# Two banks for layer 2, ScalarE subtracts the mean, and new queue orders in a two-layer graph attention kernel

## The chip, the cores and the metric

The kernel runs on one core of one Trainium2 chip. The metric is the device time of one launch, in microseconds (us). Three runs of the kernel before gave 389.94, 391.28 and 391.70 us, so its median is 391.28 us.

## The reference

There are 64 graphs of 128 nodes, each node with 256 features. The block normalises each node's features, runs two layers of graph attention over the normalised features and adds the input back:

```
h   = relu((x - mean(x)) / sqrt(var(x) + 1e-5))
mask = (adj > 0) | identity
layer 1 (4 heads of 128 features), per graph and head:
  xl   = h @ W1;  e[s,d] = leaky_relu(xl[s].a_src + xl[d].a_dst)   where mask, else -1e9
  attn = softmax over s;   out[d] = sum_s attn[s,d] xl[s] + b1;    h1 = elu(out)
layer 2 (1 head of 256 features): the same with W2, a_src2, a_dst2, b2
result = x + layer 2
```

## The kernel before, in words

One graph is one tile: 128 partitions are its 128 nodes. Four graphs make a group; the input x, the adjacency matrix, the transposed mask, the scale of the normalisation and one small step of layer 2 are made per group. Everything else is done graph by graph.

The stages of one graph b, with the line in the kernel before and the engine (DVE is VectorE, ACT is ScalarE, POOL is GpSimd, PE is TensorE, SP is the queue that issues DMAs):

- DVE takes the statistics (`stats` L616, `mean_var` L647). POOL subtracts the mean from the 128x256 tile (`hn` L280). POOL makes 1/sqrt(var+eps) once per group (`rstd` L257, L261).
- PE transposes `hn` into PSUM (`p_hT` L462). ACT takes relu of it as the high part of a split number (`hT_hi` L387), DVE makes the low part (`hT_lo` L573). PE multiplies by W1 in eight matmuls with the high part (L454) and four with the low part (L516). DVE scales the product by `rstd` into `xl` (L677).
- SP writes the four source scores of `xl` to DRAM (L164) and reads them back broadcast over all partitions (`arow` L189). POOL adds the mask (`zpre` L289, 128x512), ACT adds the destination score with a leaky relu (`z` L340, four instructions), DVE takes the negated maximum (`minus_top` L581), ACT takes exp with its sum (`e` L379, four instructions), DVE the reciprocal (`rden` L668), POOL the product (`prob` L322). PE transposes it (`p_turn` L496), ACT copies it out (`probT` L396).
- PE makes the four heads' outputs (`p_o1` L538). ACT takes the exp of elu (`elu_exp` L366), DVE makes `h1T` (L653) and `h1T_hi` (L661), POOL `h1T_lo` (L308). PE multiplies by W2 (eight matmuls L528, four L469), DVE adds the bias: `xl2` (L639).
- Once per group POOL splits the four graphs' source scores of layer 2 (L265 to L271), PE transposes them (L443), ACT copies them out (`rows2` L371).
- Layer 2 of a graph: PE writes the scores (two matmuls L507, L508), ACT makes `z2` (L404), DVE `minus_top2` (L587), ACT `e2` (L358), PE transposes `e2` ("turn2", L479), DVE copies it out (`e2T` L567), PE multiplies by `xl2` ("o2", L487), DVE adds x (`result` L691), SP stores it (L184).

All PSUM results of layer 2 lie in one bank, `p_o2`: scores in columns 0 to 127, turn2 in 128 to 255, o2 in 256 to 511. The transposed source scores (`p_rows2`) have a part of another bank, `p_mask`.

Each engine runs a function `body(t)` for t = -9 to 110. In a turn t the engine goes through its stages in an order written out by hand, and each stage has its own distance: `b = t - 20` means that the stage treats graph t-20 in turn t. So an engine's instructions are in a fixed order, and semaphores hold an instruction until its inputs are there and its buffer is free. The order in a turn before is, with the distance:

- PE: rows2 transpose; L454 (21); hT (20); L469 (29); turn2 (36); o2 (37); prob transpose (26); scores (34); L516 (21); L528 (28); p_o1 (26).
- ACT: z (25); e2 (36); elu_exp (27); rows2; e (25); hT_hi (20); probT (26); z2 (34).
- POOL: hn (24); zpre (29); split of the source scores; h1T_lo (33); rstd; prob (30).
- DVE: e2T (37); hT_lo (21); minus_top (25); minus_top2 (35); neg_mask; stats (17); rden2 (36); xl2 (29); mean_var (17); h1T, h1T_hi (27); rden (25); xl (21); result (37).
- SP: scores out (29); adj; mask transpose; x; result out (47); scores back (29).

The result of graph b waits for `z2` of graph b+3 (`min(b + 4, NB)` counts graphs from one), and in a turn turn2 and o2 stand ahead of the scores. Since no two engines may be in one bank at the same time, all of layer 2's steps follow one another there.

The setup of the weights stands in the same queues at fixed turns: POOL's `w1_low` (L239), `w2_products` (L245) and `w2_low` (L251) among them.

## Time and profile before

| | |
|---|---|
| median of three runs | 391.28 us (389.94 to 391.70) |
| profiled execution | 390.88 us, of which the span of the trace is 389.10 us |
| mean granted clock of TensorE | 0.973 of full speed; 1.00 up to 360 us, 0.50 from 370 us on |
| PE busy, PE weight loads busy | 355.3 us (91%), 333.3 us (86%) |
| POOL busy | 341.9 us (88%) |
| ACT busy | 317.9 us (82%) |
| DVE busy | 313.5 us (81%) |
| DMA | 109 GB/s on average |

The busy time of an engine is the union of its instructions. Instructions of one engine overlap at their ends, so that in the timeline the start of one to the start of the next is shorter than the duration of the first; where an engine isn't waiting, that distance is what an instruction costs it. PE's matmuls are pipelined, and its weight loads (PEld) show better how full it is. A duration that the profile gives for two or more equal instructions in a row is that of all of them.

### The profile page before, as it was taken

To read this page: it belongs to the slowest core of one execution; us is meant where nothing else is said; L and a number is where in the kernel's file an instruction comes from. 1 tells how busy PE (TensorE), PEld (TensorE's weight loads), DVE (VectorE), ACT (ScalarE), POOL (GpSimd) and SP (SyncE) were. 2 spreads that over 40 slices of the span, in tenths; PEclk is the share of its full clock that TensorE was granted. 3 is DMA by queue.
4 is the path that set the end of the run, shared out by engine and by line. 5 is a ranking of instruction groups with operands and counts; after the bars stand their busy time and mean duration, and the time that the engine had idled before them with its cause. 6 is when DMAs were issued, how large, how long until landed. Compare 5 with 4: busy or idle time off the path is not lost.

```text
span 389.1 us, 10343 instructions
## 1 busy us (share of the span) xinstructions
PE 355.3 (91%) x2801; PEld 333.3 (86%) x2801; DVE 313.5 (81%) x859; ACT 317.9 (82%) x1172; POOL 341.9 (88%) x372
## 2 busy tenths in 40 slices
PE   4776899899999999999999999999999999989753
PEld 3665898899999999999999999999999999978521
DVE  1677788788998989989898999898998988977522
ACT  3129989798989999998989898999999998997321
POOL 4599999999999999999999999999999999886200
PEclk9999999999999999999999999999999999999955
DMA  6474553434525364754647372625464343331111
GB/s 196 141 149 72 150 102 114 100 97 79 152 71 163 75 169 87 138 114 102 141 91 165 85 165 76 159 79 156 95 128 112 99 95 78 82 83 42 55 41 54
DMA packets 55112, 42.35 MB, mean 109 GB/s; under 512 B 20616, under 2 KB 46864, under 8 KB 55056
## 3 DMA queue, kind: packets, MB, share of 16 engines
q1 hardware_dynamic: 55040, 41.70, 45.1%
q8 instruction: 23, 0.38, 0.5%
q14 instruction: 33, 0.27, 0.4%
q10 hardware_dynamic: 16, 0.00, 0.0%
HBM read 31.07 MB, written 8.52 MB: 102 GB/s over the span
## 4 chain that ended last, share of the span: by engine, by line
POOL 35%; PE 32%; issue 15%; ACT 10%; DVE 4%; DMA 2%; POOLq 1%; SPq 1%; DVEq 0%; ACTq 0%
POOL prob L322 12%; POOL zpre L289 9%; POOL hn L280 8%; PE p_xl L528 6%; PE p_xl L454 6%; PE p_o L538 5%; ACT z L340 5%; PE p_o L487 3%; PE p_xl L516 3%; POOL h1T_lo L308 3%; PE p_turn L496 3%; PE p_xl L469 3%; ACT e L379 2%; DMA b_all<-in_L_gnn_b_dram 2%; PE p_hT L462 1%
## 5 line engine op out<-in xcount | busy, mean ns | idle before, releaser
L379 ACT ACTIVATE e<-z,minus_top 128x128 f32<-128x128 f32 x256 | 99.4, 395 | 1.7 <-DVE minus_top L581 1.5
L340 ACT ACTIVATE z<-zpre,xl 128x128 f32<-128x128 f32 x256 | 81.8, 395 | 18.0 <-POOL zpre L289 17.8
L289 POOL TENSOR_TENSOR zpre<-arow,maskT 128x512 f32<-128x512 f32 x64 | 91.7, 1433 | 0.0
L308 POOL TENSOR_TENSOR h1T_lo<-h1T,h1T_hi 128x512 fp32r<-128x512 f32 x64 | 82.6, 1291 | 2.9 <-DVE h1T_hi L661 2.3
L322 POOL TENSOR_TENSOR prob<-e,rden 128x512 f32<-128x512 f32 x64 | 73.5, 1149 | 4.7 <-DVE rden L668 4.7
L538 PE MATMUL p_o<-probT,xl 128*128 128x128 f32 x512 | 68.6, 277 | 4.0 <-ACT probT L396 3.9
L538 PEld LDWEIGHTS p_o<-probT,xl 128*128 128x128 f32 x512 | 62.5, 191 | 6.3 <-ACT probT L396 5.7
L280 POOL TENSOR_SCALAR hn<-xs,mean_var 128x256 f32<-128x256 f32 x64 | 60.0, 937 | 5.6 <-PE p_hT L462 3.1
L528 PE MATMUL p_xl<-w_hi,h1T_hi 128*128 128x258 f32 x256 | 64.7, 284 | 0.0
L528 PE MATMUL p_xl<-w_lo,h1T_hi 128*128 128x258 f32 x256 | 64.1, 283 | 0.0
L454 PE MATMUL p_xl<-w_hi,hT_hi 128*128 128x260 f32 x256 | 57.3, 305 | 5.0 <-DVE xl L677 4.5
L581 DVE TENSOR_REDUCE minus_top<-z 128x4 f32<-128x512 f32 x64 | 43.8, 684 | 19.4 <-ACT z L340 17.7
L677 DVE SCALAR_TENSOR_TENSOR xl<-p_xl,rstd,b_all 128x520 f32<-128x520 f32 x64 | 47.3, 739 | 7.6 <-PE p_xl L516 7.3
L454 PE MATMUL p_xl<-w_lo,hT_hi 128*128 128x260 f32 x256 | 52.4, 286 | 0.0
L379 ACT ACTIVATION_READ_ACCUMULATOR e<-z,minus_top 128x1 f32 x256 | 49.9, 195 | 0.0
L528 PEld LDWEIGHTS p_xl<-w_lo,h1T_hi 128*128 128x128 f32 x256 | 48.5, 189 | 0.0
L528 PEld LDWEIGHTS p_xl<-w_hi,h1T_hi 128*128 128x128 f32 x256 | 48.2, 188 | 0.1
L516 PE MATMUL p_xl<-w_hi,hT_lo 128*128 128x260 f32 x256 | 46.8, 305 | 0.0
L469 PE MATMUL p_xl<-w_hi,h1T_lo 128*128 128x258 f32 x256 | 46.3, 303 | 0.0
L366 ACT ACTIVATE elu_exp<-p_o,minus_one 128x512 f32<-128x512 f32 x64 | 43.5, 679 | 2.6 <-PE p_o L538 1.4
L691 DVE SCALAR_TENSOR_TENSOR result<-p_o,rden,xs 128x256 f32<-128x256 f32 x64 | 30.6, 478 | 18.4 <-ACT z L404 14.1
L454 PEld LDWEIGHTS p_xl<-w_hi,hT_hi 128*128 128x128 f32 x256 | 39.8, 192 | 6.4 <-ACT hT_hi L387 4.0
(81 smaller groups left out, 797.3 us busy)
## 6 DMA issues: line engine op xcount, KB each, us to landing
arow<-a_scr SPq DMA_DIRECT2D x64, 256.0 KB, 4.0
out_dram<-result SPq DMA_DIRECT2D x64, 128.0 KB, 3.6
xs<-in_x_dram SPq DMA_DIRECT2D x15, 512.0 KB, 5.3
adj_raw<-in_adj_dram SPq DMA_DIRECT2D x16, 256.0 KB, 4.5
a_scr<-xl SPq DMA_DIRECT2D x64, 2.0 KB, 3.3
arow<-in_L_gnn_W_dram SPq DMA_DIRECT2D x2, 256.0 KB, 3.2
w<-in_L_gnn_W_dram SPq DMA_DIRECT2D x1, 512.0 KB, 7.5
xs<-in_x_dram SPq DMA_DIRECT2D x1, 384.0 KB, 6.1
```

Source lines behind the costliest of these rows:

```text
L280: pool.tensor_scalar(hn[:, q], xs[:, b * D:(b + 1) * D], mean_var[:, g % 3, c, 0:1], None, ALU.subtract).then_inc(S["hn_ready"], 1)
L289: pool.tensor_tensor(slots(zpre[:, q]), arow[:, b % 4].rearrange("p (s a) -> p a s", a=4), maskT[:, g % MS, c].unsqueeze(1).to_broadcast([ ...
L308: pool.tensor_tensor(h1T_lo[:, q], h1T[:, q], h1T_hi[:, q].bitcast(fp32), ALU.subtract)\
L322: pool.tensor_tensor(slots(prob[:, q]), slots(e[:, q]), rden[:, q].unsqueeze(2).to_broadcast([128, 4, 128]), ALU.mult)\
L340: last = act.activation(z[:, q, its], zpre[:, q, its], ACT.Prelu, bias=xl[:, b % XS, 1, FEAT + a:FEAT + a + 1], alpha=SLOPE)
L379: last = act.activation(e[:, q, its], z[:, q, its], ACT.Exp, bias=minus_top[:, q, a:a + 1], accum_out=den[:, q, a:a + 1])
L454: nc.tensor.matmul(p_xl[:, half, 0:XW], hT_hi[:, q, c, :], w[:, c, half, :], start=(c == 0 and n == 0), stop=False)
L469: mm = nc.tensor.matmul(p_xl2[:, 0:YW], h1T_lo[:, q, h * 128:(h + 1) * 128], w2_hi[:, h, :], start=False, stop=(h == H - 1))
L516: mm = nc.tensor.matmul(p_xl[:, half, 0:XW], hT_lo[:, q, c, :], w1_hi[:, c, half, :], start=False, stop=(c == KC - 1))
L528: nc.tensor.matmul(p_xl2[:, 0:YW], h1T_hi[:, q, h * 128:(h + 1) * 128], w[:, h, :], start=(h == 0 and n == 0), stop=False)
L538: mm = nc.tensor.matmul(p_o1[:, h * 128:(h + 1) * 128], xl[:, b % XS, h // HALF, (h % HALF) * F:(h % HALF + 1) * F], probT[:, q, h * 128:( ...
L677: dve.scalar_tensor_tensor(out=xl[:, b % XS], in0=p_xl[:, :, 0:XW], scalar=rstd[:, g % 3, c:c + 1], in1=b1_all[:], op0=ALU.mult, op1=ALU.a ...
```

## The change

1. `p_o2` has two banks. Graph b uses bank b % 2 for its scores, turn2, o2. The bank `p_mask` is gone. turn2 is now written over the scores (columns 0 to 127), and `p_rows2` has moved into bank 0 of `p_o2`, columns 128 to 191, with waits that keep it apart from graphs of even number.
2. The subtraction of the mean leaves POOL. DVE makes the negated mean, a 128x1 instruction per graph, and ACT makes `hn` as an Identity activation with that column as bias.
3. The order in a turn and the distances are new on every queue, with t = -50 to 65. A graph's stages are now written `b = t + distance`. The setup steps of the weights have other turns.

```diff
+        neg_mean = sb("neg_mean", [128, 3, G])
-        p_mask = pb("p_mask", [128, 512])
-        p_o2 = pb("p_o2", [128, 512])
-        p_rows2 = p_mask[:, 256:320].bitcast(bf16)
+        p_o2 = pb("p_o2", [128, 2, 512])
+        p_rows2 = p_o2[:, 0, 128:192].bitcast(bf16)
-        FIRST, LAST = -9, 110
+        FIRST, LAST = -50, 65
...
# POOL, taken out
-                    wait(pool, "mv_ready", b + 1)
-                    wait(pool, "hT_done", b - 1)
-                    pool.tensor_scalar(hn[:, q], xs[:, b * D:(b + 1) * D], mean_var[:, g % 3, c, 0:1], None,
-                                       ALU.subtract).then_inc(S["hn_ready"], 1)
# DVE, put in
+                b = t + 20
+                    wait(dve, "mv_ready", b + 1)
+                    dve.tensor_scalar(neg_mean[:, g % 3, c:c + 1], mean_var[:, g % 3, c, 0:1], -1.0, None, ALU.mult).then_inc(S["nm_ready"], 1)
# ACT, put in at the end of its turn
+                b = t + 20
+                    wait(act, "nm_ready", b + 1)
+                    wait(act, "hT_done", b - 1)
+                    act.activation(hn[:, q], xs[:, b * D:(b + 1) * D], ACT.Identity, bias=neg_mean[:, g % 3, c:c + 1])\
+                       .then_inc(S["hn_ready"], 1)
...
# PE, layer 2 by parity
+                b = t + 4
+                    wait(pe, "e2T_ready", b - 1)
+                    wait(pe, "rows2_ready", g + 1)
+                    nc.tensor.matmul(p_o2[:, q, 0:128], ident_bf[:, :], maskT[:, g % MS, c, :], start=True, stop=False)
+                    nc.tensor.matmul(p_o2[:, q, 0:128], pick[:, c, :], rows2[:, g % 2], start=False, stop=True)\
+                      .then_inc(S["score2_done"], 1)
+                b = t + 3
+                    wait(pe, "e2_ready", b + 1)
+                    wait(pe, "result_ready", b - 1)
+                    nc.tensor.transpose(p_o2[:, q, 0:128], e2[:, q], ident[:, :]).then_inc(S["turn2_done"], 1)
+                b = t + 3
+                    wait(pe, "e2T_ready", b + 1)
+                    wait(pe, "result_ready", b - 1)
+                    if b % G == 2:
+                        wait(pe, "rows2_ready", min(b // G + 2, NG))
+                    nc.tensor.matmul(p_o2[:, q, 256:512], e2T[:, q], xl2[:, g % 3, c, 0:DO], start=True, stop=True)\
+                      .then_inc(S["o2_done"], 1)
...
# DVE
+                    if b % G == 2:
+                        wait(dve, "rows2_done", min(b // G + 2, NG))
+                    dve.tensor_copy(e2T[:, q], p_o2[:, q, 0:128]).then_inc(S["e2T_ready"], 1)
-                    wait(dve, "z2_ready", min(b + 4, NB))
+                    wait(dve, "z2_ready", min(b + 3, NB))
-                    dve.scalar_tensor_tensor(out=result[:, b % 4], in0=p_o2[:, 256:512], scalar=rden2[:, b % 4:b % 4 + 1],
+                    dve.scalar_tensor_tensor(out=result[:, b % 4], in0=p_o2[:, b % 2, 256:512], scalar=rden2[:, b % 4:b % 4 + 1],
# ACT
+                    wait(act, "e2T_ready", G * g - 1)
                     act.activation(rows2[:, g % 2], p_rows2, ACT.Copy).then_inc(S["rows2_ready"], 1)
```

The order in a turn after (the number is what is added to t):

- PE: scores (4); prob transpose (12); turn2 (3); rows2 transpose; p_o1 (11); first eight matmuls of xl (18); hT (19); first eight of xl2 (10); last four of xl (18); o2 (3); last four of xl2 (10).
- ACT: hT_hi (18); e2 (3); e (13); z2 (4); z (14); rows2; elu_exp (11); probT (12); hn (20).
- POOL: h1T_lo (8); prob (11); zpre (13); rstd; split of the source scores.
- DVE: neg_mask; xl (17); xl2 (9); rden (13); negated mean (20); hT_lo (18); e2T (3); stats (22); minus_top2 (4); mean_var (22); rden2 (3); result (2); minus_top (14); h1T, h1T_hi (11).
- SP: scores back (14); result out (-2); x; mask transpose; adj; scores out (16).

`w2_products` stands ahead of POOL's first zpre, as before.

## Rows read from the trace of the kernel before

**Rows 1.** Windows, a middle stretch: length, busy of PE, PEld, DVE, ACT, POOL; clock

```profile
214.64:298.76 84.12, 83.65 (x695) 80.60 (x694) 76.17 (x213) 78.11 (x293) 82.89 (x90) 1.00 0.51 121
```

**Rows 2.** Waits of all engines, 130.49 to 298.76 us: total, times, longest

```profile
ACT z L340 <- POOL zpre L289: 8.2, 16, 0.7
```

**Rows 3.** Timeline of POOL: start, duration, instruction; the zpre of graphs 5 and 57

```profile
47.53 1.44 POOL L289 TENSOR_TENSOR zpre<-arow,maskT 128x512 f32<-128x512 f32 x1
...
234.78 0.94 POOL L280 TENSOR_SCALAR hn<-xs,mean_var 128x256 f32<-128x256 f32 x1
235.68 1.43 POOL L289 TENSOR_TENSOR zpre<-arow,maskT 128x512 f32<-128x512 f32 x1
...
319.77 1.44 POOL L289 TENSOR_TENSOR zpre<-arow,maskT 128x512 f32<-128x512 f32 x1
```

**Rows 4.** Timeline of ACT, one turn in which it waits for nothing

```profile
246.86 0.37 ACT L387 ACTIVATE hT_hi<-p_hT 128x256 fp32r<-128x256 f32 x1
247.12 0.58 ACT L396 ACTIVATE probT<-p_turn 128x512 f32<-128x512 f32 x1
247.60 0.36 ACT L404 ACTIVATE z<-p_o,xl 128x128 f32<-128x128 f32 x1
247.85 1.27 ACT L340 ACTIVATE z<-zpre,xl 128x128 f32<-128x128 f32 x4
249.02 0.40 ACT L358 ACTIVATE e<-z,minus_top 128x128 f32<-128x128 f32 x1
...
251.51 0.38 ACT L387 ACTIVATE hT_hi<-p_hT 128x256 fp32r<-128x256 f32 x1
```

**Rows 5.** Lines, 130.49 to 298.76 us: count, then busy us and mean ns

```profile
L628 DVE RECIPROCAL rden<-den 128x1 f32<-128x1 f32 x32 | 4.6, 145 | 0.0
L371 ACT ACTIVATE rows<-p_mask 128x128 bf16<-128x128 bf16 x8 | 2.1, 258 | 0.0
```

**Rows 6.** Timeline of PE's weight loads, the prob transposes of two neighbouring graphs

```profile
240.89 0.42 PEld L496 LDWEIGHTS p_turn<-ident,prob 128*128 128x128 f32 x4 [0.51 <-POOL prob L322]
...
245.88 0.14 PEld L496 LDWEIGHTS p_turn<-ident,prob 128*128 128x128 f32 x1
```

**Rows 7.** Timeline of POOL and DVE, a prob alone and one beside neg_mask

```profile
244.33 1.04 POOL L322 TENSOR_TENSOR prob<-e,rden 128x512 f32<-128x512 f32 x1
...
281.28 0.68 DVE L605 SCALAR_TENSOR_TENSOR neg_mask<-adj_raw,off_diag_neg 128x512 bf16<-128x512 int32 x1
281.29 1.58 POOL L322 TENSOR_TENSOR prob<-e,rden 128x512 f32<-128x512 f32 x1
```

**Rows 8.** Timeline of the end: from the last xl2 to the last result

```profile
364.38 0.43 DVE L639 TENSOR_TENSOR xl<-p_xl,b_all 128x258 f32<-128x258 f32 x1
...
373.94 0.48 DVE L691 SCALAR_TENSOR_TENSOR result<-p_o,rden,xs 128x256 f32<-128x256 f32 x1 [2.31 <-ACT z L404]
374.34 0.28 DVE L567 COPY e2T<-p_o 128x128 f32<-128x128 f32 x1
374.53 0.27 DVE L587 TENSOR_REDUCE minus_top<-z 128x1 f32<-128x128 f32 x1
...
374.76 0.45 PE L479 MATMUL p_o<-ident,e 128*128 128x128 f32 x1 [1.74 <-DVE e2T L567]
375.00 1.06 PE L487 MATMUL p_o<-xl,e2T 128*128 128x256 f32 x2
...
376.81 0.48 DVE L691 SCALAR_TENSOR_TENSOR result<-p_o,rden,xs 128x256 f32<-128x256 f32 x1 [1.93 <-ACT z L404]
...
386.37 0.48 DVE L691 SCALAR_TENSOR_TENSOR result<-p_o,rden,xs 128x256 f32<-128x256 f32 x1 [1.47 <-PE p_o L487]
```

**Rows 9.** Timeline of the start: first scores read back, first zpre

```profile
19.52 0.57 SPq L189 DMA_DIRECT2D arow<-a_scr  x1
...
25.06 1.39 POOL L289 TENSOR_TENSOR zpre<-arow,maskT 128x512 f32<-128x512 f32 x1
```

**Rows 10.** DMA issues: count, KB each, median us from issue to landing

```profile
arow<-a_scr SPq DMA_DIRECT2D x64, 256.0 KB, 4.0
```

More of the change, by code:

```diff
@@ L366, in body @@
                     act.activation(elu_exp[:, q], p_o1[:, :], ACT.Exp, bias=minus_one[:, :]).then_inc(S["eexp_ready"], 1)
[L367 to L389 removed]
+                b = t + 12
                 if graph(b):
@@ new lines, in body @@
+                if t == -13:
+                    w2_column_sums()
+                b = t + 12
+                if graph(b):
+                    q = b % 2
+                    wait(pe, "prob_ready", b + 1)
+                    wait(pe, "probT_ready", b)
+                    for a in range(4):
+                        its = slice(a * 128, (a + 1) * 128)
+                        mm = nc.tensor.transpose(p_turn[:, its], prob[:, q, its], ident[:, :])
+                    mm.then_inc(S["turn_done"], 1)
@@ L510, in body @@
-                b = t - 21
-                if graph(b):
-                    q = b % 2
-                    wait(pe, "hT_lo_ready", b + 1)
-                    for c in range(KC):
-                        for half in range(2):
-                            mm = nc.tensor.matmul(p_xl[:, half, 0:XW], hT_lo[:, q, c, :], w1_hi[:, c, half, :],
-                                                  start=False, stop=(c == KC - 1))
-                    mm.then_inc(S["xl_done"], 1)
-                b = t - 28
+                b = t + 10
```

523 lines of the change are left out of this document (253 added, 270 removed).

## The prediction

> **What bounds the kernel now.** I read the windows by engine first, then the waits, then the timeline of each engine over one turn, and last the timeline of the end.
>
> The windows give 84.12 us for 16 graphs in the middle, 5.26 us a graph, at a granted clock of 1.00 [rows 1]. Busy in it are PE 83.65, its weight loads 80.60, DVE 76.17, ACT 78.11, POOL 82.89. Four engines are nearly full, so a share of busy time doesn't tell which sets the pace. The waits do: ACT waits for POOL's zpre, 8.2 us in 32 graphs [rows 2], and POOL in this window is idle 1.23 us of 84. POOL sets the pace: 5.18 us of work a graph (82.89 / 16) and 0.08 of gaps. Between the zpre of graph 5 and that of graph 57 lie 272.24 us, 52 turns of 5.235 us [rows 3]. The rest of the 389.1 us is a start (47.5 us to that first zpre) and an end. At the end the engines are mostly idle. From the last `xl2` at 364.38 to the last `result` at 386.37 pass 21.99 us [rows 8], and there the chain through the one bank of layer 2 is the bound: each result waits for ACT's z2 of a later graph, and the next turn2 waits for DVE.
>
> So there are three parts to price: the turn in the middle (52 times), the end, and the start.
>
> **The turn in the middle.** POOL: hn costs from its start 234.78 to that of zpre 235.68, 0.90 us [rows 3]. Without it POOL has 5.18 - 0.90 = 4.28 us a graph and no longer binds.
>
> ACT: the busy sum holds overlaps and must not be used. The turn without a wait runs from hT_hi at 246.86 to the next at 251.51, 4.65 us [rows 4]. rows2 (258 ns once in four graphs, at most 0.065 a graph [rows 5]) makes it 4.7. Next comes the new Identity, 128x256 from SBUF with a bias column, an instruction that the trace lacks. From below: hT_hi is 128x256 from PSUM without bias and costs 0.26 (246.86 to 247.12). From above: POOL's 0.90. Nearest: z is from SBUF with a bias column and costs 1.17 / 4 = 0.29 for 128 columns (247.85 to 249.02), and 256 more columns cost probT against hT_hi 0.48 - 0.26 = 0.22, so 128 more cost 0.11. I take 0.29 + 0.11 = 0.40. ACT then has 4.7 + 0.4 = 5.1 us a graph.
>
> PE: between the starts of the weight loads of two neighbouring prob transposes lie 245.88 - 240.89 = 4.99 us, and in it PE waits for nothing that the group shows [rows 6]. The rows2 transpose adds little; I take 5.0. No matmul is added or taken away.
>
> DVE: 76.17 / 16 = 4.76 us busy a graph [rows 1]. The negated mean is 128x1; the nearest row is the 128x1 reciprocal, 145 ns with its overlap [rows 5]. From below it is nothing, as it can fill a gap. So DVE has at most 4.9.
>
> The largest is ACT with 5.1, PE follows with 5.0. To this come gaps. POOL as the pace setter had 0.08. With ACT and PE so close and each in a fixed order, I take 0.06 more than nothing, thus 5.16. In the new orders I looked for a wait that closes a ring inside one turn. hn waits for the transpose of the graph two before it (`hT_done`, b-1 counted from one), so it isn't one. e2 feeds turn2, hT_hi feeds the matmuls, probT feeds p_o1, and each has a large part of a turn; the tightest is e to rden to minus_top on DVE. Saved: 52 x (5.235 - 5.16) = 3.9 us, call it 4. If the gap were nothing, 5.10, it would be 7.
>
> SP: each order there keeps the same DMAs. Scores go out one turn after xl and come back two turns later, so their 4.0 us landing [rows 10] lies beside more than a turn of 5 us. In the same turn the result is stored ahead of the scores going out; its own result was ready long before. I cost SP at nothing; if a reading back came late, ACT's z would wait for it, up to 4 us once, not each turn.
>
> **The end.** Before, one cycle goes from result at 373.94 to result at 376.81, 2.87 us [rows 8], at half the clock: PE's o2 (1.06), then the scores and z2 stand in the same cycle as turn2. After, o2, the next graph's scores and z2 go in the other bank. What remains as the chain from turn2 to turn2: turn2 0.45, e2T 0.28, minus_top2 0.27, e2 with the read of its accumulator 0.50 (0.40 in [rows 4], and 0.1 estimated for the read behind it), and 0.3 for four handovers (turn2 starts 0.14 after e2T ends in [rows 8], and some are back to back): 1.8 us. After the last xl2 there come: xl2 0.43, the split of the source scores, transpose and copy of rows2 and the last turns of graphs 58 and 59 beside it, together 2.6 (estimate from xl2 0.43, rows2 0.26, turn2 0.45 and four small POOL instructions); scores and z2 of graph 60, 0.5; three cycles of 1.8 for graphs 61 to 63, 5.4; z2 0.4; then minus_top2, e2, turn2, e2T, o2 of graph 63, 0.27 + 0.50 + 0.45 + 0.28 + 1.06 and handovers 0.4, 3.0. Sum 11.9 against 21.99: 10 us saved. From the dear side: with a cycle of 2.2 us (2.87 less half of turn2's 0.45 and of o2's 1.06, as if only the clock's part went, and rounded up) the sum is 13.1, and 9 are saved; if besides graphs 56 to 59 are late by two such cycles when the last xl2 comes, 4.5. From the cheap side: a cycle of 1.6, with no handover dearer than 0.05, saves 11.
>
> **The start.** The first scores are read back at 19.52 [rows 9] and land 4.0 later [rows 10], at 23.5, but zpre begins at 25.06, as POOL still has w2_products and an hn ahead of it. Without the hn instructions it can begin on landing: 1.5 us saved, at most; at worst nothing, as the reading back now stands behind the scores of two later graphs. I take 1.2. From there to full load ACT isn't full, so hn costs nothing.
>
> Sum: 4 + 10 + 1.2 = 15.2 us. The profiled execution took 390.88 us with a span of 389.10, so I expect 390.9 - 15.2 = 375.7 us for such an execution. It lay 0.4 under the median of 391.28; I forecast 376.0 us.
>
> **A rule against it.** Where DVE's neg_mask (two inputs in SBUF) runs beside prob, prob takes 1.58 us in place of 1.04 [rows 7]: POOL lost 0.54, and neg_mask itself nothing. The Trainium skill, "SBUF — State Buffer", section "SBUF: two separate sides", says that DVE and GpSimd share a pair of ports as an exclusive lock for a whole instruction, and that a DVE instruction with two SBUF inputs or in a two-port mode needs it; the trace agrees with its 1.58. By that rule DVE could also be the one that waits, and whether a 128x1 fp32 instruction from SBUF to SBUF counts as two-port no row shows. This makes the second rival.
>
> **Rivals.**
>
> 1. *Only the end gains (19%).* ACT, PE and DVE hold each other up by the 0.15 that POOL's loss gave, and the turn stays at 5.24 or so. For it: four engines over 90% full, each in a fixed order. Against it: POOL with 4.28 has slack now. Saved 10 + 1.2: 379.9 us.
>
> 2. *The negated mean waits for POOL (6%).* If it needs what POOL holds, it waits for the rest of a POOL instruction of 1.0 to 1.4 us, on average 0.6, in each turn; DVE gets 4.9 + 0.6 = 5.5 us, of which POOL's gaps give some back: 5.4 a turn. 52 x 0.165 = +8.6, less 11.2: 388.7 us.
>
> 3. *Slower: the waits of ACT stay, and hn comes on top (5%).* In the middle ACT is idle (84.12 - 78.11) / 16 = 0.38 us a graph by its busy sum, and 5.26 - 4.7 = 0.56 by what a turn costs. If that idle time belongs to the rings with PE and DVE and not to POOL, the turn becomes 5.1 + 0.56 = 5.66: +22 us, less 11.2, 402 us. It decides from a turn of 5.235 + 11.2 / 52 = 5.45 on. The same bound is passed if the Identity costs 0.75 or more. Against it: the waits name POOL's zpre as the largest by far.
>
> 4. *The end doesn't do what it says (9%).* Moving rows2 into bank 0 and turn2's wait for the result of the graph two before may chain the banks again. Then 3 of the 10 us come: 382.8 us.
>
> **How the numbers follow.** The forecast has 60%, with its own range of 371 to 380 us (no gaps in the turn and a cycle of 1.6 us below; the end at 6 above). The rivals have 19, 6, 5 and 9%, and 1% is left for something else. A range of 369 to 385 us leaves out rivals 2 and 3 and a little of each side. A difference of 0.5%, 2 us, is what a measurement tells from no change. Faster than 389.3: the forecast, rivals 1 and 4 and half of rival 2, 91%; I take 0.89 for what I may have misread. Within 2 us: 0.05. Slower: 0.06.
>
> **What would show it.** In the windows of the middle, ACT's turn at 5.1 to 5.2 with hn at 0.40 from start to start, and POOL idle 15% or more; in the waits, POOL waiting for rden or h1T_hi and no longer ACT for zpre. From the last xl2 to the last result, 12 us in place of 22, with results 1.8 us apart. First zpre near 23.8. It is wrong if the turn is above 5.25, if hn takes more than 0.5, if the negated mean takes more than 0.3 or DVE shows idle time ahead of it, or if the results at the end stay over 2.2 us apart.

## The result, and the profile after

The changed kernel takes 370.34 us (median of four runs, 369.47 to 371.98), the kernel before in the same comparison 391.49 us. The ratio is 0.947, with a 95% interval of 0.943 to 0.951. The forecast was 376.0 us, 369 to 385. So the sign and the range held, and the gain was underestimated: 21 us instead of 15. The narrower range of the forecast's own path, 371 to 380 us with 60% on it, was missed by 0.7 us.

The profiled execution of after took 369.47 us with a span of 367.6 us, against 389.1 before. I cut both spans at the same events. z0 is the start of POOL's first zpre (k counts from zero), z5, z17 and z57 those of later graphs.

| stretch | before, us | after, us | difference | forecast |
|---|---|---|---|---|
| start to z0 | 25.06 | 24.04 | -1.0 | -1.2 |
| z0 to z5 | 22.47 | 20.87 | -1.6 | 0 |
| z5 to z17 (12 turns) | 61.92 | 55.77 | -6.2 | -0.9 |
| z17 to z57 (40 turns) | 210.32 | 204.90 | -5.4 | -3.0 |
| z57 to the last xl2 | 44.61 | 48.62 | +4.0 | 0 |
| last xl2 to last result | 21.99 | 10.71 | -11.3 | -10 |
| rest | 2.73 | 2.69 | 0.0 | 0 |

The forecast's column gives its 4 us for 52 turns in equal shares.

These are the events in the timeline of POOL (start, duration, instruction), the zpre of graphs 5, 17 and 57 in the kernel after. Those of graphs 5 and 57 before are in [rows 3], that of graph 17 was at 109.45 us.

```profile
44.91 1.42 POOL L299 TENSOR_TENSOR zpre<-arow,maskT 128x512 f32<-128x512 f32 x1
...
100.68 1.44 POOL L299 TENSOR_TENSOR zpre<-arow,maskT 128x512 f32<-128x512 f32 x1
...
305.58 1.44 POOL L299 TENSOR_TENSOR zpre<-arow,maskT 128x512 f32<-128x512 f32 x1
```

The window of the middle in after, the columns as in [rows 1]: length, then busy of PE, PEld, DVE, ACT and POOL, and the granted clock.

```profile
114.00:282.00 168.00, 168.00 (x1419) 164.63 (x1419) 161.10 (x471) 168.00 (x631) 140.68 (x149) 1.00 0.46 120
```

PE and ACT are both busy 168.00 of 168.00 us, POOL has gone from 98.5% in [rows 1] to 84%. The waits of after between 100 and 300 us say the same: ACT no longer stands among those that wait for zpre [rows 2], and POOL now waits for DVE.

```profile
POOL h1T_lo L281 <- DVE h1T L694: 22.2, 19, 1.5
```

The chain that ended last, over the whole of after, runs through PE:

```profile
PE 80%; ACT 7%; issue 4%; DVE 3%; POOL 3%; DMA 2%; SPq 1%; ACTq 0%; DVEq 0%; POOLq 0%
```

The new Identity in ACT's timeline of after, between probT and hT_hi, and the next hT_hi. From hn to hT_hi it is 0.40 us, from one hT_hi to the next 5.25 us in this turn (it holds a rows2), and 5.08 to 5.12 us in turns without; the mean over four turns is 5.14 us.

```profile
203.96 0.51 ACT L406 ACTIVATE hn<-xs,neg_mean 128x256 f32<-128x256 f32 x1
204.36 0.38 ACT L331 ACTIVATE hT_hi<-p_hT 128x256 fp32r<-128x256 f32 x1
...
209.61 0.39 ACT L331 ACTIVATE hT_hi<-p_hT 128x256 fp32r<-128x256 f32 x1
```

The negated mean on DVE, all 64 of after (duration in ns: least, median, largest). DVE shows no idle time ahead of any of them:

```profile
L622 DVE TENSOR_SCALAR neg_mean<-mean_var x64: 116/123/148, 10.5 to 309.5; 128x1 f32<-128x1 f32 x64
```

Between z5 and z17, layer 2 has not begun at first: ACT's first z2 is at 68.69 us, and till then its turn lacks z2 and e2. The spacing of hT_hi is 4.42 us there, with 4.64 to 4.70 in turns that hold more, and 5.05 to 5.22 once layer 2 runs. Two hT_hi of that stretch in after:

```profile
53.41 0.38 ACT L331 ACTIVATE hT_hi<-p_hT 128x256 fp32r<-128x256 f32 x1
57.83 0.39 ACT L331 ACTIVATE hT_hi<-p_hT 128x256 fp32r<-128x256 f32 x1
```

Before, the same stretch had turns of 5.16 us on average: POOL's list of work was as long there as in the middle, and POOL was busy 49.38 of the 50 us from 50 to 100 us.

The end in the timeline of after, from the last xl2 to the last result, the answer to [rows 8], with one whole cycle from turn2 to turn2 (L475 is turn2):

```profile
354.20 0.42 DVE L596 TENSOR_TENSOR xl<-p_xl,b_all 128x258 f32<-128x258 f32 x1 [1.47 <-PE p_xl L549]
...
359.90 0.46 DVE L681 SCALAR_TENSOR_TENSOR result<-p_o,rden,xs 128x256 f32<-128x256 f32 x1
...
360.51 0.31 PE L475 MATMUL p_o<-ident,e 128*128 128x128 f32 x1
...
360.86 0.29 DVE L638 COPY e2T<-p_o 128x128 f32<-128x128 f32 x1 [0.49 <-PE p_o L475]
361.07 0.28 DVE L656 TENSOR_REDUCE minus_top<-z 128x1 f32<-128x128 f32 x1
...
361.33 0.47 DVE L681 SCALAR_TENSOR_TENSOR result<-p_o,rden,xs 128x256 f32<-128x256 f32 x1
361.38 0.40 ACT L339 ACTIVATE e<-z,minus_top 128x128 f32<-128x128 f32 x1 [0.39 <-DVE minus_top L656]
...
361.95 0.31 PE L475 MATMUL p_o<-ident,e 128*128 128x128 f32 x1
...
364.91 0.48 DVE L681 SCALAR_TENSOR_TENSOR result<-p_o,rden,xs 128x256 f32<-128x256 f32 x1 [0.40 <-PE p_o L542]
```

Results come 1.43 us apart, where it was 2.87. Of the cycle, 0.35 us lies between the starts of turn2 and e2T, 0.21 to minus_top2, 0.31 to e2, and 0.57 from there (with the read of the accumulator) to the next turn2. Turn2 takes 0.31 us where it took 0.45: the granted clock is still full here. A window of the end of before, and one of after that holds its last result (the third number from the right is the granted clock):

```profile
370.00:380.00 10.00, 4.68 (x17) 2.73 (x15) 3.15 (x13) 2.98 (x12) 0.00 (x0) 0.50 0.12 40
```

```profile
364.00:366.00 2.00, 0.70 (x2) 0.30 (x2) 1.00 (x4) 0.00 (x0) 0.00 (x0) 1.00 0.38 131
```

In before the clock was at half (1.2 of 2.4 GHz) already from 368 us on: windows of one us have it at 1.00 up to 367 and at 0.50 from 368. PE had been busy 0.97 us of the 3 us ahead of that. The last 18 us of results ran so. In after it is at 1.00 up to 367 us, and the last result begins at 364.91.

So the 2.87 us aren't the chain's alone. After the last xl2 before has one distance of results at the full clock, 2.21 us:

```profile
365.60 0.48 DVE L691 SCALAR_TENSOR_TENSOR result<-p_o,rden,xs 128x256 f32<-128x256 f32 x1 [0.79 <-ACT z L404]
...
367.81 0.48 DVE L691 SCALAR_TENSOR_TENSOR result<-p_o,rden,xs 128x256 f32<-128x256 f32 x1 [1.27 <-ACT z L404]
```

### The profile page after: what moved, and what is told of

It reads as the page before. It is cut to its first block, busy times and chain, and to the rows that moved or that the text cites. A ratio compares the mean times of both kernels' runs of the same rounds, so it can differ in the third digit from the quotient of the medians.

```text
span 367.6 us, 10468 instructions
## 1 busy us (share of the span) xinstructions
PE 345.5 (94%) x2801; PEld 330.9 (90%) x2801; DVE 322.0 (88%) x923; ACT 335.7 (91%) x1236; POOL 283.8 (77%) x308
## 4 chain that ended last, share of the span: by engine, by line
PE 80%; ACT 7%; issue 4%; DVE 3%; POOL 3%; DMA 2%; SPq 1%; ACTq 0%; DVEq 0%; POOLq 0%
PE p_xl L502 15%; PE p_xl L523 14%; PE p_o L488 14%; PE p_o L542 7%; PE p_xl L531 7%; PE p_xl L549 7%; PE p_turn L464 7%; PE p_hT L512 3%; ACT e L348 2%; PE p_o L475 2%; DMA b_all<-in_L_gnn_b_dram 2%; ACT z L374 2%; POOL zpre L299 1%; PE p_o L452 1%; PE p_o L453 1%
## 5 line engine op out<-in xcount | busy, mean ns | idle before, releaser
L281 POOL TENSOR_TENSOR h1T_lo<-h1T,h1T_hi 128x512 fp32r<-128x512 f32 x64 | 86.3, 1349 | 39.9 <-DVE h1T L694 28.5
L348 ACT ACTIVATE e<-z,minus_top 128x128 f32<-128x128 f32 x256 | 102.5, 446 | 0.0
L290 POOL TENSOR_TENSOR prob<-e,rden 128x512 f32<-128x512 f32 x64 | 66.6, 1040 | 11.1 <-DVE rden L602 9.9
L523 PE MATMUL p_xl<-w_hi,h1T_hi 128*128 128x258 f32 x256 | 69.6, 304 | 0.4 <-DVE xl L596 0.4
L523 PE MATMUL p_xl<-w_lo,h1T_hi 128*128 128x258 f32 x256 | 64.2, 282 | 0.0
L348 ACT ACTIVATION_READ_ACCUMULATOR e<-z,minus_top 128x1 f32 x256 | 62.6, 246 | 0.0
L549 PE MATMUL p_xl<-w_hi,h1T_lo 128*128 128x258 f32 x256 | 51.8, 324 | 0.0
L523 PEld LDWEIGHTS p_xl<-w_hi,h1T_hi 128*128 128x128 f32 x256 | 48.4, 189 | 0.6 <-DVE h1T_hi L702 0.6
L523 PEld LDWEIGHTS p_xl<-w_lo,h1T_hi 128*128 128x128 f32 x256 | 48.6, 190 | 0.0
L391 ACT ACTIVATE elu_exp<-p_o,minus_one 128x512 f32<-128x512 f32 x64 | 46.6, 728 | 1.2 <-PE p_o L488 1.2
L694 DVE SCALAR_TENSOR_TENSOR h1T<-elu_exp,p_o 128x512 f32<-128x512 f32 x64 | 43.4, 678 | 1.7 <-ACT elu_exp L391 1.6
L702 DVE SCALAR_TENSOR_TENSOR h1T_hi<-elu_exp,p_o 128x512 fp32r<-128x512 f32 x64 | 43.5, 680 | 0.0
L531 PE MATMUL p_xl<-w_hi,hT_lo 128*128 128x260 f32 x256 | 42.3, 288 | 0.0
```

The costliest lines, as they stand in the source:

```text
L281: pool.tensor_tensor(h1T_lo[:, q], h1T[:, q], h1T_hi[:, q].bitcast(fp32), ALU.subtract)\
L290: pool.tensor_tensor(slots(prob[:, q]), slots(e[:, q]), rden[:, q].unsqueeze(2).to_broadcast([128, 4, 128]), ALU.mult)\
L348: last = act.activation(e[:, q, its], z[:, q, its], ACT.Exp, bias=minus_top[:, q, a:a + 1], accum_out=den[:, q, a:a + 1])
L391: act.activation(elu_exp[:, q], p_o1[:, :], ACT.Exp, bias=minus_one[:, :]).then_inc(S["eexp_ready"], 1)
L523: nc.tensor.matmul(p_xl2[:, 0:YW], h1T_hi[:, q, h * 128:(h + 1) * 128], w[:, h, :], start=(h == 0 and n == 0), stop=False)
L531: mm = nc.tensor.matmul(p_xl[:, half, 0:XW], hT_lo[:, q, c, :], w1_hi[:, c, half, :], start=False, stop=(c == KC - 1))
```

## The experiments

All ratios are to the kernel before, measured again beside each run (medians 391.1 to 392.1 us), with their 95% intervals. Each profiled run has been cut at the same events as above. The columns after the ratio are in us:

| kernel | median, us | ratio | z0 | z0-z5 | z5-z17 | one turn, z17-z57 | z57-xl2 | xl2-result |
|---|---|---|---|---|---|---|---|---|
| before | 391.5 | 1 | 25.06 | 22.47 | 61.92 | 5.258 | 44.61 | 21.99 |
| after | 370.34 | 0.947 | 24.04 | 20.87 | 55.77 | 5.122 | 48.62 | 10.71 |
| before, two banks only | 385.77 | 0.985 (0.981 to 0.990) | 25.11 | 22.85 | 61.77 | 5.244 | 45.48 | 14.76 |
| before, hn on ACT only | 386.56 | 0.987 (0.982 to 0.991) | 24.71 | 23.89 | 59.97 | 5.172 | 47.14 | 21.01 |
| before, both | 389.51 | 0.992 (0.989 to 0.996) | 25.61 | 22.35 | 59.62 | 5.321 | 47.33 | 17.83 |
| after, hn on POOL | 382.88 | 0.974 (0.967 to 0.981) | 25.20 | 24.95 | 61.02 | 5.130 | 47.71 | 11.07 |
| after, half an hn | 371.92 | 0.949 (0.946 to 0.953) | 24.40 | 23.55 | 55.25 | 5.133 | 48.69 | 10.70 |
| after, less PE | 369.01 | 0.944 (0.941 to 0.947) | 25.92 | 21.44 | 55.77 | 5.111 | 47.39 | 10.71 |
| after, both cuts | 364.27 | 0.931 (0.928 to 0.934) | 25.88 | 21.53 | 55.09 | 5.004 | 46.96 | 11.02 |
| before, neg_mask later in its turn | 391.18 | 1.000 (0.997 to 1.003) | 24.21 | 22.59 | 61.83 | 5.228 | 45.59 | 21.99 |
| before, neg_mask two turns earlier | 388.45 | 0.994 (0.990 to 0.997) | 26.64 | 24.94 | 62.95 | 5.160 | 44.72 | 20.65 |
| after, hn on POOL, neg_mask moved | 398.06 | 1.019 (1.014 to 1.024) | 24.80 | 26.50 | 63.65 | 5.485 | 47.48 | 11.08 |
| after, hn twice | 393.35 | 1.005 (1.003 to 1.008) | 24.80 | 23.77 | 61.11 | 5.512 | 48.50 | 10.70 |
| after, every fourth hn on POOL | 375.08 | 0.960 (0.955 to 0.964) | 24.94 | 22.85 | 57.26 | 5.133 | 47.61 | 11.05 |

The stretches are of one execution each, and where the times of a kernel scatter, that one can lie off the median: after with hn on POOL took 379.71 us when profiled, the fastest of four, and before with neg_mask two turns earlier 390.85 us, the slowest of ten. The two columns of the start scatter as well: after with less PE differs from after ahead of z5 only by two matmuls a graph fewer for xl2, and reaches z5 at 47.36 us where after reached it at 44.91. After with half an hn, which also does less work, reaches it at 47.95.

**The parts alone, in the old orders.** The two banks only:

```diff
-        p_mask = pb("p_mask", [128, 512])
-        p_o2 = pb("p_o2", [128, 512])
+        p_o2 = pb("p_o2", [128, 2, 512])
...
-                    nc.tensor.transpose(p_o2[:, 128:256], e2[:, q], ident[:, :])
+                    wait(pe, "result_ready", b - 1)
+                    nc.tensor.transpose(p_o2[:, q, 128:256], e2[:, q], ident[:, :])
```

In the same run the rows2 transpose stands behind turn2 in PE's turn and waits for a result of the group before, and the result no longer waits for a later z2.

> The kernel before with only layer 2 put in two banks by parity (scores, turn2, o2 of a graph in its own bank, rows2 in bank 0, the result no longer waits for a later z2), old orders, the mean still on POOL. Theory A (the end gained by the two banks themselves, 11.3 us in the change): the turn stays at 5.26 us, from the last xl2 to the last result 12 to 15 us in place of 22.0, time 382 to 385 us. Rival (the end gained by the new order and distances, the banks only allow it): the stretch stays above 19 us, time 388 to 392 us.

Measured: 385.77 us, 0.8 above theory A's range. The middle doesn't move (5.244 us a turn), the end shrinks by 7.2 us to 14.76, as theory A has it. Two neighbouring results at the end of this kernel, 1.78 us apart, at a granted clock of 1.00 (it is at half from 379 us on, in before from 368):

```profile
369.09 0.48 DVE L679 SCALAR_TENSOR_TENSOR result<-p_o,rden,xs 128x256 f32<-128x256 f32 x1 [0.71 <-issue]
370.87 0.48 DVE L679 SCALAR_TENSOR_TENSOR result<-p_o,rden,xs 128x256 f32<-128x256 f32 x1 [0.61 <-issue]
```

So most of the end's gain comes with the banks alone, and next to nothing elsewhere. At the full clock the distance of two results goes from 2.21 us before to 1.78 with the banks and 1.43 in after. The rest of before's 2.87 is the clock: four of its distances at half the clock (2.88, 3.25, 2.87, 2.88) add up to 11.9 us, and at 2.21 each would be 8.8. By this estimate some 3 of the 7.2 us come from the clock that stays up, and no run here has the one without the other. For the comparison of the whole end it is fair to add the stretch ahead of it: from z57 to the last result before took 66.60 us, the banks alone 60.24, after 59.33. The -11.3 and the +4.0 of the first table belong together. For graph 40, in the steady middle, the way from zpre to xl2 took 26.26 us before (5.0 turns) and takes 29.08 after (5.7 turns); the way from xl2 to result took 44.34 (8.4 turns) and takes 37.83 (7.4 turns). So part of what the table credits to the end is work that has moved ahead of its mark, the last xl2. This isn't the work of the new orders alone: with only hn on ACT, in the old orders, the way of graph 40 from zpre to xl2 took 28.04 us.

The subtraction of the mean only, put on ACT at the end of its old turn:

```diff
# POOL
-                    pool.tensor_scalar(hn[:, q], xs[:, b * D:(b + 1) * D], mean_var[:, g % 3, c, 0:1], None,
-                                       ALU.subtract).then_inc(S["hn_ready"], 1)
# ACT, end of the turn
+                b = t - 19
+                    wait(act, "nm_ready", b + 1)
+                    act.activation(hn[:, q], xs[:, b * D:(b + 1) * D], ACT.Identity, bias=neg_mean[:, g % 3, c:c + 1])
```

> The kernel before with only the subtraction of the mean moved: DVE negates the mean, ACT makes hn at the end of its turn. One bank, all old orders. Theory A (POOL was the pace setter and ACT takes its place at 5.13 us a turn whatever the order): steady turn 5.13 to 5.2 us, and turns of about 4.5 while layer 2 hasn't begun; gain 10 to 14 us, time 377 to 381 us. Rival (the old orders close rings between ACT and PE once POOL has slack, and the new orders are what makes 5.13 possible): steady turn 5.3 us or more, time 388 to 397 us.

Measured: 386.56 us, 5.172 us a turn. Its window of the middle:

```profile
114.00:282.00 168.00, 168.00 (x1406) 164.17 (x1406) 156.52 (x466) 168.00 (x628) 139.16 (x146) 1.00 0.52 121
```

POOL has gone to 83%, and PE and ACT have become full at once, at 5.17. The gain of the relief is 0.09 us a turn. The turn is the theory's, the total isn't: it named 377 to 381 us and its rival 388 to 397. The 12 turns from z5 to z17, for which the theory had about 4.5 us each, took 5.00 us (59.97 / 12) in these orders, and from z57 to the last result 68.15 us where before took 66.60.

Both in the old orders:

> Both parts in the old orders and distances: two banks and hn on ACT. If the new orders are worth nothing of their own, 368 to 373 us (the whole change gave 370.3). If the orders carry the gain, 380 us or more. The difference to the changed kernel is the worth of the new orders.

Measured: 389.51 us, so the two together gain less than either alone, with 5.321 us a turn. The rows2 transpose stands in a bank of `p_o2` behind turn2, and ACT waits for it; POOL's prob waits for DVE's rden. The waits of this kernel from 100 to 300 us:

```profile
POOL prob L313 <- DVE rden L669: 36.9, 28, 2.8
...
ACT rows L362 <- PE p_o L477: 6.9, 9, 0.9
```

That these waits make the turn longer isn't shown. With the banks alone ACT waits for the same transpose even longer, at 5.244 us a turn:

```profile
ACT rows L369 <- PE p_o L476: 9.9, 9, 1.2
```

Neither PE (166.29 us busy of 168.00) nor ACT (162.04) is full here, so engines hold each other up, and which step does it stays open. In these old orders the two edits don't add up; this is one placing of the transpose only, and others weren't tried.

**After with hn back on POOL** (its orders and banks kept):

```diff
# POOL, end of the turn
+                b = t + 18
+                    pool.tensor_scalar(hn[:, q], xs[:, b * D:(b + 1) * D], mean_var[:, g % 3, c, 0:1], None,
+                                       ALU.subtract).then_inc(S["hn_ready"], 1)
# ACT
-                    act.activation(hn[:, q], xs[:, b * D:(b + 1) * D], ACT.Identity, bias=neg_mean[:, g % 3, c:c + 1])
```

> The changed kernel with hn given back to POOL at the end of its turn, no negated mean; banks and new orders stay. Theory A: POOL is again the pace setter with 5.18 us of work and a turn of 5.26, the turns before layer 2 begins are 5.1 again, the end keeps its 11 us: 369.5 us span-wise plus 13 to 15, time 382 to 386 us. Rival (the middle gained by the new orders, not by moving hn): time 370 to 375 us.

Measured: 382.88 us. The total is inside theory A's range, but for another reason than it gave, and this was the surprise. In the middle the profiled execution has 5.130 us a turn where theory A had 5.26, against 5.122 in after, with POOL as full as before:

```profile
114.00:282.00 168.00, 168.00 (x1418) 164.62 (x1417) 159.16 (x436) 162.14 (x598) 165.40 (x180) 1.00 0.51 124
```

In the new orders, moving hn off POOL buys nothing in the middle of this execution. It buys 5.2 us between z5 and z17, where ACT has room, and about 5 us ahead of z5 (of which the start's scatter leaves up to 3 open). The other three executions were 1.3 to 6.5 us slower than the profiled one, and no trace says where. What changed on POOL is its mean prob: 1186 ns before, 1042 here. Before, prob started with neg_mask beside it once in four turns [rows 7]; here neg_mask stands beside hn, and both take their own time:

```profile
204.60 0.96 POOL L317 TENSOR_SCALAR hn<-xs,mean_var 128x256 f32<-128x256 f32 x1
204.98 0.69 DVE L572 SCALAR_TENSOR_TENSOR neg_mask<-adj_raw,off_diag_neg 128x512 bf16<-128x512 int32 x1
```

That gives the theory of the next three runs: the collision of neg_mask with prob, 0.54 us in four turns, was the difference of 0.13 a turn. In after itself, with hn on ACT, neg_mask isn't free of POOL either. It meets h1T_lo once in four turns, 1.61 us where h1T_lo alone takes 1.28, and POOL, which had been waiting for DVE, has room for it:

```profile
195.11 0.68 DVE L572 SCALAR_TENSOR_TENSOR neg_mask<-adj_raw,off_diag_neg 128x512 bf16<-128x512 int32 x1
195.33 1.61 POOL L281 TENSOR_TENSOR h1T_lo<-h1T,h1T_hi 128x512 fp32r<-128x512 f32 x1 [1.16 <-DVE h1T L694]
```

**Before, neg_mask moved in its turn** to between h1T and h1T_hi (the block of [rows 7]'s instruction moved 47 lines down, nothing else).

> The kernel before, with one edit: VectorE's neg_mask (every fourth turn) moved in its turn from where it lies beside GpSimd's prob to between the evictions h1T and h1T_hi. In the kernel before, prob took 1.58 us on average beside neg_mask and 1.04 us alone, and GpSimd is busy all the time. Theory: this collision is what set the 5.26 us a turn; without it GpSimd's turn is 0.135 us shorter, 5.12 us, and over some 50 turns 5 to 7 us go: 384.5 to 387 us. In the kernel with ScalarE's hn back on GpSimd the pace was 5.13 us with this collision gone. Rival: neg_mask meets another operation of GpSimd in its new place (h1T_lo, which it delays as it delayed prob), or TensorE's old order bounds at its own 5.17 to 5.24 us: 388 to 391.5 us, no change to be told. Slower side: neg_mask holds up h1T_hi by 0.69 us every fourth turn and TensorE waits for it: 5.3 us a turn, 393 to 396 us.

Measured: 391.18 us, no change, and the rival is seen at work. prob is back at 1041 ns, but the collision went to h1T_lo (its mean from 1293 to 1404 ns):

```profile
199.12 0.78 DVE L652 SCALAR_TENSOR_TENSOR neg_mask<-adj_raw,off_diag_neg 128x512 bf16<-128x512 int32 x1
199.28 1.76 POOL L308 TENSOR_TENSOR h1T_lo<-h1T,h1T_hi 128x512 fp32r<-128x512 f32 x1
```

**Before, neg_mask two turns of four earlier**, where by the trace POOL has its hn:

```diff
-                if t % G == 2 and group((t - 22) // G):
-                    g = (t - 22) // G
+                if t % G == 0 and group((t - 20) // G):
+                    g = (t - 20) // G
```

> The kernel before, with VectorE's neg_mask left at its place within the turn but issued two turns earlier of the four, where by the trace of before GpSimd starts hn (207.89 us) as VectorE ends its second maximum (207.94 us), and VectorE then waits 0.44 us for TensorE. In the run that only moved neg_mask within its turn it met h1T_lo (1.76 us instead of 1.28) and nothing was gained; beside hn, in the kernel with new orders and hn on GpSimd, it cost nothing (0.96 against 0.93 us). Theory: without a collision GpSimd's four turns are 0.5 us shorter, 5.12 to 5.17 us a turn (the upper end is what TensorE's old order took when GpSimd was relieved of hn), 384 to 388.5 us. Rival: the collision is not what sets 5.26 us a turn (the cycle runs through TensorE in the old order): 5.23 to 5.26 us and 389.5 to 392 us, even with prob and h1T_lo at 1.04 and 1.29 us throughout.

Measured: 388.45 us, with 5.160 us a turn, inside the theory's 5.12 to 5.17. In the middle neg_mask lies beside hn, and what it costs is that it reaches into zpre, by 0.13 us in this turn and up to 0.23 in others:

```profile
210.64 0.92 POOL L280 TENSOR_SCALAR hn<-xs,mean_var 128x256 f32<-128x256 f32 x1
211.11 0.69 DVE L605 SCALAR_TENSOR_TENSOR neg_mask<-adj_raw,off_diag_neg 128x512 bf16<-128x512 int32 x1
211.53 1.56 POOL L289 TENSOR_TENSOR zpre<-arow,maskT 128x512 f32<-128x512 f32 x1
```

Its windows have PE busy 168.00 of 168.00 at this pace, as in the run with hn on ACT in the old orders. So this one edit of DVE's queue has 0.10 of the 0.136 us a turn that the whole change brought to the middle, in the old orders and with hn on POOL. The median moved by 2.6 us only. The profiled execution, the slowest of its ten, gained nothing in all, as its start was 4 us later (one neg_mask, at 44.56 us, took 3.11 us, and z0 came 1.6 later).

**After with hn on POOL, neg_mask moved onto prob**: the same block put behind hT_lo in DVE's turn.

> The kernel after with hn on GpSimd (382.9 us, 5.130 us a turn, GpSimd busy throughout), and in it neg_mask moved in VectorE's turn by some 2 us, from beside hn to beside prob (prob started at 206.83 us, the new place is at 207.0 us). Theory, the collision is worth 0.5 us every fourth turn on a full GpSimd: prob 1.04 to 1.17 us on average, 5.130 to 5.25 us a turn, and some 55 turns by 0.12 us more: 388 to 390 us. Rival: the new orders took the gain in another way, the pace stays at 5.13 us: 382 to 384 us.

Measured: 398.06 us, much slower than either account, so the theory had the price wrong. I took what [rows 7] show: POOL loses 0.54. This time POOL lost nothing and DVE was shut out:

```profile
214.31 1.32 POOL L281 TENSOR_TENSOR h1T_lo<-h1T,h1T_hi 128x512 fp32r<-128x512 f32 x1
...
215.09 3.43 DVE L621 SCALAR_TENSOR_TENSOR neg_mask<-adj_raw,off_diag_neg 128x512 bf16<-128x512 int32 x1
215.54 1.08 POOL L290 TENSOR_TENSOR prob<-e,rden 128x512 f32<-128x512 f32 x1
216.54 1.44 POOL L299 TENSOR_TENSOR zpre<-arow,maskT 128x512 f32<-128x512 f32 x1
...
219.43 0.24 POOL L256 TENSOR_SCALAR var_eps<-mean_var 128x4 f32<-128x4 f32 x1 [1.45 <-DVE mean_var L658]
```

In [rows 7] neg_mask had begun 0.01 us ahead of prob. Here it began while h1T_lo was running, and ended 0.54 us after zpre's end: it waited out three POOL instructions that followed one another without a gap. Eleven of the 16 neg_mask of this kernel took 2.9 us or more, and the turn went from 5.130 to 5.485 us: 1.42 us in four turns, 16 times 1.42 = 23 us at most, against 15.2 us between the medians. The Trainium skill, "SBUF — State Buffer", section "SBUF: two separate sides", says that whichever of the two starts first gets the port pair for its whole instruction and the other blocks. Both directions are in these traces: DVE first, POOL + 0.48 (h1T_lo at 199.28); POOL first, DVE + 2.75. The section counts any GpSimd instruction that reads SBUF as one that contends, and hn is one. The run before this one, before with neg_mask two turns earlier, shows it at two places ahead of its middle:

```profile
86.71 0.68 DVE L605 SCALAR_TENSOR_TENSOR neg_mask<-adj_raw,off_diag_neg 128x512 bf16<-128x512 int32 x1
86.75 1.43 POOL L280 TENSOR_SCALAR hn<-xs,mean_var 128x256 f32<-128x256 f32 x1
...
107.72 0.93 POOL L280 TENSOR_SCALAR hn<-xs,mean_var 128x256 f32<-128x256 f32 x1
107.77 0.98 DVE L605 SCALAR_TENSOR_TENSOR neg_mask<-adj_raw,off_diag_neg 128x512 bf16<-128x512 int32 x1
```

With neg_mask 0.04 us ahead, hn took 1.43 us in place of 0.93; with hn 0.05 ahead, neg_mask took 0.98 in place of 0.68. But where neg_mask began 0.38 us or more behind hn, as at 204.98 and 211.11 above, it took its 0.68 to 0.69 us while hn was still running. So hn held it back only over its first third, not for the whole instruction, and there the measurement decides.

**Which engine sets the 5.12 us.** Less work for ACT, less for PE, and both. The first leaves out the subtraction in half of hn's columns, the second the low part of W2 for heads 2 and 3, two of the eight matmuls of L523:

```diff
# half of hn on ACT
-                    act.activation(hn[:, q], xs[:, b * D:(b + 1) * D], ACT.Identity, bias=...)
+                    act.activation(hn[:, q, 0:128], xs[:, b * D:b * D + 128], ACT.Identity, bias=...)
# less PE
-                        for n, w in enumerate((w2_hi, w2_lo)):
+                        for n, w in enumerate((w2_hi, w2_lo) if h < 2 else (w2_hi,)):
```

> The kernel after, but ScalarE's Identity for hn computes only 128 of its 256 columns; the rest of hn is a constant written once (half of the subtraction of the mean is left out). It takes some 0.11 us a turn from ScalarE (0.51 us for 256 columns, estimated 0.40 us for 128) and nothing from any other engine. In the profile of the changed kernel TensorE and ScalarE are both busy 84.00 of 84.00 us between 130 and 214 us, at 5.12 us a turn. Theory: both set the pace together (TensorE's turn of the kernel after, without a wait, is 5.12 us), so the steady stretch between the 18th and the 58th subtraction of layer 1 stays at 5.09 to 5.13 us a turn, and the whole gains at most 1.5 us: 368.5 to 370.5 us. Rival A, ScalarE alone sets the pace and TensorE only waits in slices too short to be seen: 5.02 us a turn, some 66 turns times 0.10 less, 363 to 365 us.

Measured: 371.92 us, 5.133 us a turn, so the turn doesn't move. The total is 1.4 us above the theory's range; in the profiled execution z5 came 3.0 us later than in after.

> The kernel after with two of the eight matmuls with w2_lo of each graph left out (heads 2 and 3: the low half of the weights is not multiplied there). It takes some 0.24 us a turn from TensorE and nothing from ScalarE. Theory: both engines set the pace together, ScalarE's turn without a wait is 5.13 us (20.5 us for four turns), so the steady stretch stays at 5.10 to 5.14 us a turn and the whole gains under 1.5 us: 368.5 to 370.5 us. Rival B, TensorE alone sets the pace: 4.9 us a turn (then ScalarE would have to have some slack that its 84.00 of 84.00 us does not show), 356 to 361 us.

Measured: 369.01 us, 5.111 us a turn.

> The kernel after with both cuts: half of the columns of hn on ScalarE (0.11 us a turn) and two of the eight matmuls with w2_lo (0.24 us a turn on TensorE) left out. Theory, both engines set the pace together: now the pace falls to ScalarE's new turn, 5.02 us, or to VectorE's (80.56 of 84.00 us, 4.91 us a turn) if that is later; 0.10 us times some 60 turns, 363 to 366 us. If one alone set the pace, this run equals that one of the two single cuts which gained, 363 to 365 us for ScalarE alone, 356 to 361 us for TensorE alone. Rival: the pace is set by a ring through several engines and not by one's work, then it moves by less than 0.05 us a turn, 367 to 370 us.

Measured: 364.27 us, 5.004 us a turn. The windows of the middle, half an hn, less PE, both, in this order:

```profile
114.00:282.00 168.00, 168.00 (x1417) 164.53 (x1416) 160.46 (x466) 167.74 (x632) 139.37 (x147) 1.00 0.49 120
```

```profile
114.00:282.00 168.00, 165.99 (x1357) 158.19 (x1355) 159.41 (x469) 168.00 (x636) 139.53 (x147) 1.00 0.47 119
```

```profile
114.00:282.00 168.00, 166.78 (x1386) 161.52 (x1385) 162.78 (x480) 168.00 (x651) 142.94 (x151) 1.00 0.47 121
```

Each cut alone gains at most 0.01 us a turn, both together 0.118, which is what the half hn frees on ACT (from start to start 0.29 us where it was 0.40). Both engines set the pace together. In the third window ACT is full and PE isn't: PE could have gone lower still.

**hn twice on ACT**, into a spare buffer first:

```diff
+                    act.activation(hn2[:, q], xs[:, b * D:(b + 1) * D], ACT.Identity, bias=neg_mean[:, g % 3, c:c + 1])
```

> The kernel after with ScalarE's Identity for hn done twice (the first into a spare buffer that nobody reads). It adds 0.40 us a turn to ScalarE (start to start, hn 203.96 us to hT_hi 204.36 us) and nothing elsewhere. Halving hn gained nothing by itself and 5 us together with a cut on TensorE, so both engines are at 5.12 us. Theory: upward ScalarE's work counts in full, 5.52 us a turn, 66 turns by 0.40: 394 to 398 us, slower than the kernel before. Rival: ScalarE's 84.00 of 84.00 us busy holds time in which it waits (records overlap), then less than 0.3 us a turn is seen: 380 to 390 us.

Measured: 393.35 us and 5.512 us a turn, 0.39 more. Upward, ACT's work counts in full; downward it counted for nothing until PE was cut too. The total lies just below the forecast, since I counted 66 turns and the span grew by 24.4 us, some 62 turns' worth.

**Every fourth hn on POOL**, with nothing left out:

```diff
# POOL
+                if graph(b) and b % G in (1,):
+                    pool.tensor_scalar(hn[:, q], xs[:, b * D:(b + 1) * D], mean_var[:, g % 3, c, 0:1], None, ALU.subtract)
# ACT
-                if graph(b):
+                if graph(b) and b % G not in (1,):
```

> The kernel after with hn of every fourth graph put on GpSimd, which waits 22 us for VectorE's h1T between 100 and 300 us: nothing is left out. ScalarE's turn is 0.10 us shorter on average, GpSimd's 0.22 us longer (70.3 to 74 of 84 us). Theory: TensorE sets 5.12 us as well, so nothing is gained, as in the run with half of hn left out: 369 to 371.5 us. Rival: the pace falls with ScalarE's work, since the half hn cost something elsewhere: 365 to 367 us. Slower side: GpSimd does its hn late in its turn and TensorE's transpose waits for it every fourth turn: 373 to 377 us.

Measured: 375.08 us, 4.7 slower than after. The middle stays at 5.133 us as the theory says, but it named 369 to 371.5. The time of the slower side (373 to 377) came, at another place: z0 to z17 took 3.5 us more and z0 came 0.9 later, and the middle took no longer. In that stretch of after, ACT is full (50.00 of the 50 us from 50 to 100 us) and POOL is busy 44.48, so by the sums a quarter of the hn should have fitted. But PE's transpose waits for POOL's hn there, as the slower side had it, and ACT's hT_hi waits for the transpose. The waits of this kernel from 24 to 105 us, of which after has none for hn:

```profile
ACT hT_hi L339 <- PE p_hT L523: 3.3, 2, 2.5
PEld p_hT L523 <- POOL hn L317: 1.7, 2, 1.1
```

From z0 to z1, z4 to z5 and z8 to z9, where POOL does an hn, it takes 0.95 to 1.02 us longer than in after, and these three make 2.95 of the 3.5 us. I found no version that beats after without leaving work out.

## Why the prediction was right, and where it was wrong

**The middle, what bounds.** The first reading was right: POOL set the pace, and it does so no longer. The sizes of ACT's and DVE's turns were right: hn 0.40 us forecast and 0.40 measured, ACT 5.1 and 5.14, DVE at most 4.9 and 161.10 of 168 us busy (4.91). PE's was too small: 5.0 forecast, and it is full at 5.12 to 5.13 us, in the run with half an hn too, where ACT has less to do. With ACT forecast at 5.1, that didn't hurt the sum. The Trainium skill, "ScalarE: Activation LUTs", section "What ACT_TABLE_LOAD costs", gives an activation with a bias column about 280 ns and 0.833 ns a column, with 93 ns of overlap; for 256 columns this makes, as an estimate from its figures, 0.49 and from start to start 0.40. The trace agrees with 0.51 and 0.40.

**The middle, the sum.** "52 x (5.235 - 5.16)" was the mis-sized term: 4 us forecast, 11.6 measured from z5 to z57 (272.24 to 260.67). It took two kinds of turns for one. The last 40 came out at 5.122 us (the "if the gap were nothing" of the forecast), and gave 5.4. The first 12 gave 6.2, since until 68.69 us ACT has no layer 2 in its turn, while POOL's turn was as long as ever. The same error is in the sentence on the start, "from there to full load ACT isn't full, so hn costs nothing": it was POOL that was full, and hn cost its 0.90 there. In the run with hn back on POOL this stretch went from 55.77 to 61.02. It takes the new orders too: with hn moved in the old ones it went only from 61.92 to 59.97.

**The middle, the cause.** The step "without it POOL no longer binds" is right, but moving hn is only one of two ways to it. In the old orders hn on ACT alone gives 5.172 us a turn and neg_mask moved alone 5.160; in both PE is busy 168.00 of 168.00 us. So either edit takes POOL out of the way, and each has 0.09 to 0.10 of the 0.136 us that the middle gained. In the new orders neg_mask is away from prob in any case, and where hn stands makes next to no difference (5.130 on POOL, 5.122 on ACT). The prediction had the row [rows 7] and weighed it only as a danger of the new instruction. It was also 0.135 us of each turn on the engine that set the pace. What is left, from 5.16 to 5.12, came with the new orders.

**The end.** Forecast 10, measured 11.3, from the cycle: 1.8 forecast, 1.43 measured. The clock was taken at half as in before; it is full, turn2 0.31 for 0.45, and where one instruction ends and the next begins they overlap more than I allowed. That part of the gain (0.66 of the 2.87 us by the one distance at full clock, 2.21) has no term in the forecast. Another was missing beside it: a graph's xl2 comes 0.7 of a turn later behind its zpre, and 4.0 us come back between z57 and the last xl2. Counted from z57 on, the end gained 7.3 us. That the forecast's 10 came so near to 11.3 is in part luck, as it depends on this mark.

**The start.** First zpre forecast at 23.8, measured at 24.04, again waiting for the scores read back. In the other kernels with this head of program it stood at 24.4 to 25.9, so the 1.0 us is within what one run differs from the next, and the term is neither borne out nor refuted.

**The sum**, -15.2, came from 4 + 10 + 1.2; by the same headings it was 11.6 - 4.0, 11.3 and 2.6 (with z0 to z5). Two terms that were too small, and one that was missing with the other sign, together left it within the range.

**The rivals.** Only the end gains (379.9): no, the turn fell to 5.122 us. Its condition, engines that hold each other up, is seen in the run with both parts in the old orders, at 5.321 us. The negated mean waits for POOL (388.7): no; it took 116 to 148 ns, with no idle time ahead of it. Slower, ACT's waits stay (402): no; ACT is busy 168.00 of 168.00 us. Its waits were POOL's. The end doesn't do what it says (382.8): no; the results are 1.43 us apart.

**What stays open.** Why the old orders with full PE stay at 5.16 to 5.17 us and the new ones at 5.12; only the whole of the orders was changed. Which step of the old orders makes the two parts together slower than either alone. How the end's gain divides between the banks and the clock that stays up with them. And how much of the 5 us ahead of z5 between after and its version with hn on POOL is scatter.

## What to carry to other kernels

Price a move from one engine to another stretch by stretch: where the receiving engine has room the move gains, and where it is full, or becomes so, it gains almost nothing. When an engine that sets the pace shows one instruction that is longer in some turns than in others, look for who stands beside it before moving work: here an edit of one queue had 0.10 of the 0.136 us a turn of the middle, though only 2.6 of the 21 us in all. When two engines are full at once, cut both or neither. And when the clock falls in one kernel and not in the other, take distances at the same clock before crediting a chain.
